# First attention layer of a language-model tower: position term by transposes, softmax per score bank, values copy on ScalarE, output bias added first

## The diff under test

The position term enters the score banks with `is_transpose=True` instead of as a plain product with the identity. The maximum is two instructions, one for each score bank, and each has its own count of `negmax0`; the exponentials count `p0` for each bank, ScalarE copies the keys between the two halves, and TensorE waits for each bank apart. The copy of the values moves from VectorE to ScalarE, behind the exponentials. The output bias `bo0` is added to all of `h` once, before the position stage, instead of per block after the residual; the centring of the expert weights moves ahead of the position stage too. VectorE's order within a step becomes: maxima, xhat, copy of the transposed probabilities, residual and statistics, normalisation.

```diff
@@ -266,7 +266,7 @@
             "tok_var", "tok_rstd", "tok_xhat", "tok_h", "const_ready", "vs_ones", "ln_stats", "ln_mv",
             "ln_var", "ln_rstd", "ln_xhat", "ln_xT_psum", "ln_xT", "q_psum", "q_all", "relw", "qn_even", "qn_odd", "pos_psum",
             "pos_first", "pos_second", "att0_in0", "att0_in1", "k0_psum", "k0", "v0_psum", "v0", "s0_psum", "negmax0", "p0",
-            "pT0_psum", "pT0", "rsum", "p0_normed", "oT0_psum", "oT0", "y0_psum", "y0_added", "h0", "stored",
+            "pT0_psum", "pT0", "rsum", "p0_normed", "oT0_psum", "oT0", "y0_psum", "h0_bias", "h0", "stored",
             "waited_pe", "waited_dve")
         g = sems
 
@@ -563,22 +563,28 @@
                         if later(b, 2):
                             act.wait_ge(g["y0_psum"], b - 1)
                         act.activation(oT0[:, v], bank[6].rearrange("p (t n) -> p t n", t=NT0), ACT.Copy).then_inc(g["oT0"], 1)
-                    if live(t, 0):
-                        act.wait_ge(g["k0_psum"], t + 1)
-                        if later(t, 2):
-                            act.wait_ge(g["s0_psum"], t - 1)
-                        act.activation(kTs[:, u], bank[0].rearrange("p (t n) -> p t n", t=NT0), ACT.Copy).then_inc(g["k0"], 1)
-                    if live(t, 1):
-                        b, v = t - 1, 1 - u
-                        act.wait_ge(g["negmax0"], b + 1)
-                        if later(b, 2):
-                            act.wait_ge(g["pT0_psum"], b - 1)
-                        for odd in range(2):
+                    for odd in range(2):
+                        if live(t, 1):
+                            b, v = t - 1, 1 - u
+                            act.wait_ge(g["negmax0"], 2 * b + odd + 1)
+                            if odd == 0 and later(b, 2):
+                                act.wait_ge(g["pT0_psum"], b - 1)
                             for tile in range(NT0):
                                 e = act.activation(probs[:, v, odd, tile, :], bank[2 + odd][:, tile * P:(tile + 1) * P],
                                                    ACT.Exp, bias=negmax[:, v, odd, tile:tile + 1],
                                                    accum_out=rsum[:, v, odd, tile:tile + 1])
-                        e.then_inc(g["p0"], 1)
+                            e.then_inc(g["p0"], 1)
+                        if odd == 0 and live(t, 0):
+                            act.wait_ge(g["k0_psum"], t + 1)
+                            if later(t, 2):
+                                act.wait_ge(g["s0_psum"], t - 1)
+                            act.activation(kTs[:, u], bank[0].rearrange("p (t n) -> p t n", t=NT0), ACT.Copy).then_inc(g["k0"], 1)
+                    if live(t, 1):
+                        b, v = t - 1, 1 - u
+                        act.wait_ge(g["v0_psum"], b + 1)
+                        if later(b, 2):
+                            act.wait_ge(g["oT0_psum"], b - 1)
+                        act.activation(vs[:, v], bank[1].rearrange("p (h e) -> p h e", h=H0), ACT.Copy).then_inc(g["v0"], 1)
                     if live(t, 4):
                         b = t - 4
                         act.wait_ge(g["ln_xT_psum"], NB + b + 1)
@@ -866,10 +872,6 @@
                         c, v = t - 1, 1 - u
                         dve.wait_ge(g["pos_psum"], c + 1)
                         dve.tensor_copy(posT[:, :, :, bass.ds(8 * c + 4, 4)], bank[2 * v + 1].rearrange("p (i h b) -> p b h i", i=4, h=H0)).then_inc(g["pos_second"], 1)
-                dve.wait_ge(g["q_all"], NG * NT0)
-                steps(dve, 1, pos)
-
-
                 dve.wait_ge(g["ld_moe0"], 128)
                 dve.tensor_reduce(centre[:, 0, :], w2m, AX.X, ALU.add)
                 link(dve.tensor_reduce(centre[:, 1, :], b2m[:], AX.X, ALU.add))
@@ -877,42 +879,47 @@
                 dve.tensor_tensor(w2m, w2m, centre[:, 0, :].unsqueeze(2).to_broadcast([P, E0, P]), ALU.subtract)
                 dve.tensor_tensor(b2m[:], b2m[:], centre[:, 1, :].unsqueeze(2).to_broadcast([P, E0, P]), ALU.subtract).then_inc(g["moe0_dve"], 1)
                 dve.wait_ge(g["moe0_dve"], 1)
-
                 dve.wait_ge(g["ld_att0"], 80)
+                dve.wait_ge(g["ln_mv"], NB)
+                dve.wait_ge(g["ln_xhat"], NB)
+                dve.tensor_tensor(h[:], h[:], bo0[:].unsqueeze(1).to_broadcast([P, NB, P]), ALU.add).then_inc(g["h0_bias"], 1)
+
+                dve.wait_ge(g["q_all"], NG * NT0)
+                steps(dve, 1, pos)
+
+
+                dve.wait_ge(g["ld_att0"], 80)
 
                 def att0(t, j, u):
+                    if live(t, 1):
+                        b, v = t - 1, 1 - u
+                        dve.wait_ge(g["s0_psum"], b + 1)
+                        for odd in range(2):
+                            dve.tensor_reduce(negmax[:, v, odd], bank[2 + odd].rearrange("p (t r) -> p t r", r=P), AX.X, ALU.max,
+                                              negate=True).then_inc(g["negmax0"], 1)
                     if live(t, 4):
                         ln_xhat(1, t - 4, u)
-                    if live(t, 1):
-                        b, v = t - 1, 1 - u
-                        dve.wait_ge(g["s0_psum"], b + 1)
-                        dve.tensor_reduce(negmax[:, v], psum[:, 2:4, :].rearrange("p a (t r) -> p a t r", r=P), AX.X, ALU.max,
-                                          negate=True).then_inc(g["negmax0"], 1)
                     if live(t, 2):
                         b, v = t - 2, u
                         dve.wait_ge(g["pT0_psum"], b + 1)
                         if later(b, 2):
                             dve.wait_ge(g["oT0_psum"], b - 1)
                         dve.tensor_copy(probsT[:, v].rearrange("p a t r -> p (a t r)"), psum[:, 4:6, :].rearrange("p a c -> p (a c)")).then_inc(g["pT0"], 1)
+                    if live(t, 3):
+                        b, v = t - 3, 1 - u
+                        dve.wait_ge(g["y0_psum"], b + 1)
+                        if not isinstance(t, int) or t < 5:
+                            dve.wait_ge(g["h0_bias"], 1)
+                        dve.tensor_tensor(h[:, b, :], h[:, b, :], bank[0][:, 0:P], ALU.add).then_inc(g["h0"], 1)
+                        dve.wait_ge(g["h0"], b + 1)
+                        ln_stats(1, b, v)
                     if live(t, 1):
                         b, v = t - 1, 1 - u
-                        dve.wait_ge(g["v0_psum"], b + 1)
-                        if later(b, 2):
-                            dve.wait_ge(g["oT0_psum"], b - 1)
-                        dve.tensor_copy(vs[:, v], bank[1].rearrange("p (h e) -> p h e", h=H0)).then_inc(g["v0"], 1)
-                        dve.wait_ge(g["p0"], b + 1)
+                        dve.wait_ge(g["p0"], 2 * b + 2)
                         dve.reciprocal(rsum[:, v], rsum[:, v]).then_inc(g["rsum"], 1)
                         dve.wait_ge(g["rsum"], b + 1)
                         dve.tensor_tensor(probs[:, v], probs[:, v], rsum[:, v].unsqueeze(3).to_broadcast([P, 2, NT0, P]),
                                           ALU.mult).then_inc(g["p0_normed"], 1)
-                    if live(t, 3):
-                        b, v = t - 3, 1 - u
-                        dve.wait_ge(g["y0_psum"], b + 1)
-                        dve.tensor_tensor(h[:, b, :], h[:, b, :], bank[0][:, 0:P], ALU.add).then_inc(g["y0_added"], 1)
-                        dve.wait_ge(g["y0_added"], b + 1)
-                        dve.tensor_tensor(h[:, b, :], h[:, b, :], bo0[:], ALU.add).then_inc(g["h0"], 1)
-                        dve.wait_ge(g["h0"], b + 1)
-                        ln_stats(1, b, v)
                 steps(dve, 4, att0)
 
 
@@ -1251,7 +1258,7 @@
 
                 def routing(first, end):
                     pe.wait_ge(g["ld_moe0"], 128)
-                    pe.wait_ge(g["p0"], NB)
+                    pe.wait_ge(g["p0"], 2 * NB)
                     pe.wait_ge(g["ln_xT"], NB + end)
                     for b in range(first, end):
                         last = pe.matmul(bank[2][:, b * E0:(b + 1) * E0], xT_all[:, b, :], wgm[:], start=True, stop=True)
@@ -1263,12 +1270,12 @@
                         b, v = t - 1, 1 - u
                         pe.wait_ge(g[f"att0_in{1 - u}"], 48 * (j + u))
                         pe.wait_ge(g["k0"], b + 1)
-                        if later(b, 1):
-                            pe.wait_ge(g["p0"], b)
                         for odd in range(2):
+                            if later(b, 1):
+                                pe.wait_ge(g["p0"], 2 * b + odd - 1)
                             for tile in range(NT0):
                                 pe.matmul(bank[2 + odd][:, tile * P:(tile + 1) * P], posTs[:, v, 2 * tile + odd, :], ident[:],
-                                          start=(tile == 0), stop=False, skip_group_check=True)
+                                          start=(tile == 0), stop=False, is_transpose=True, skip_group_check=True)
                         for tile in range(NT0):
```

(15 more changed lines are left out.)

## The computation

```python
h = h + _L0_attn_ref(_layernorm(h, axis=-1), L0_attn_Wq, L0_attn_Wkv, L0_attn_Wo, L0_attn_bo, L0_attn_rel_emb)
...
dots = jnp.einsum('bhnd,bhrd->bhnr', q, k) * SCALE
seq = jnp.arange(N)
dist = jnp.clip(seq[:, None] - seq[None, :], -MAX_POS_EMB, MAX_POS_EMB) + MAX_POS_EMB
rel = rel_emb[dist]
pos_attn = jnp.einsum('bhnd,nrd->bhnr', q, rel) * SCALE
attn = jax.nn.softmax(dots + pos_attn, axis=-1)
out = jnp.einsum('bhij,bhjd->bhid', attn, v)
out = out.transpose(0, 2, 1, 3).reshape(B, N, INNER)
return out @ Wo + bo
```

## Baseline

| what | us |
|---|---|
| median of 3 runs | 805.33 (804.63 to 806.17) |
| profiled execution, time | 804.17 |
| its span | 802.4 |
| TensorE matmul busy | 672.1 (84%) |
| VectorE busy | 585.3 (73%) |
| ScalarE busy | 420.9 (52%) |
| GpSimd busy | 215.5 (27%) |
| mean granted TensorE clock | 0.925 of full speed |
| L1270, position term into the score banks, matmul busy | 35.2 |
| L578, 128 exponentials, busy | 45.0 |
| L570, 16 keys copies, busy | 9.5 (596 ns each) |
| L902, 16 values copies, busy | 10.9 (681 ns each) |

### Its profile

The page is one execution under the profiler, slowest core; times in us unless marked ns, Lnnn a source line. Parts: engine busy times, 40 slices in busy tenths (PEclk is TensorE's granted clock), DMA queues, the critical chain, the costliest instruction groups (busy, mean ns, idle before and its releaser), DMA issues.

```text
span 802.4 us, 13939 instructions
## 1 busy us (share of the span) xinstructions
PE 672.1 (84%) x4138; PEld 546.2 (68%) x4138; DVE 585.3 (73%) x1293; ACT 420.9 (52%) x1231; POOL 215.5 (27%) x329
## 2 busy tenths in 40 slices
PE   2779789999978696706999899849888999999997
PEld 1439768888867585604777777726566788888885
DVE  5746556666653869994698998537776599888886
ACT  2258444454523657622555444325666667676673
POOL 1321000101010646754533443036761120000000
PEclk9999999999977889866999999857998999999999
DMA  6100223232250000000000000000000311112120
GB/s 211 25 1 0 86 87 128 86 115 97 85 211 1 0 1 0 1 0 0 1 2 0 1 0 0 1 0 2 0 1 1 87 48 60 47 52 64 41 66 13
DMA packets 26081, 32.59 MB, mean 41 GB/s; under 512 B 4277, under 2 KB 18736, under 8 KB 25776
## 3 DMA queue, kind: packets, MB, share of 16 engines
q1 hardware_dynamic: 26040, 32.08, 12.2%
HBM read 17.33 MB, written 1.11 MB: 23 GB/s over the span
## 4 chain that ended last, share of the span: by engine, by line
PE 46%; DVE 23%; issue 12%; POOL 8%; ACT 7%; DMA 1%; DVEq 1%; SPq 0%; POOLq 0%; ACTq 0%
ACT arena L578 4%; PE psum L1242 4%; PE psum L1591 4%; PE psum L1592 4%; PE psum L1593 4%; PE psum L1578 4%; PE psum L1580 3%; PE psum L1579 3%; PE psum L1270 3%; DVE arena L1028 2%; POOL big L445 2%; DVE arena L971 2%; PE psum L1420 2%; DVE big L1045 2%; PE psum L1370 2%
## 5 line engine op out<-in xcount | busy, mean ns | idle before, releaser
L734 ACT ACTIVATE arena<-psum,b1f 128x512 f32<-128x512 f32 x128 | 83.5, 682 | 51.6 <-PE psum L1580 48.0
L1140 DVE TENSOR_TENSOR big_r<-arena,big_r 128x512 fp32r<-128x512 f32 x128 | 88.9, 706 | 8.0 <-ACT big_r L739 4.2
L396 POOL TENSOR_TENSOR var_eps<-mv,eps 128x1 f32<-128x1 f32 x32 | 6.1, 192 | 193.2 <-DVE mv L808 193.2
L616 ACT ACTIVATE big<-big 128x128 f32<-128x128 f32 x128 | 37.7, 295 | 28.1 <-DVE big L966 28.1
L1591 PE MATMUL psum<-big_r 128*128 128x512 f32 x128 | 51.0, 399 | 1.3 <-DVE big_r L1140 1.3
L1578 PE MATMUL psum<-xT_all_r,big_r 128*128 (+1 forms) x128 | 51.0, 398 | 0.4 <-DVE arena L1100 0.4
L1580 PE MATMUL psum<-wm_r,big_r 128*128 (+1 forms) x128 | 50.6, 395 | 0.0
L1592 PE MATMUL psum<-big_r 128*128 128x512 f32 x128 | 50.6, 395 | 0.0
L1579 PE MATMUL psum<-xT_all_r,big_r 128*128 (+1 forms) x128 | 50.6, 395 | 0.0
L1593 PE MATMUL psum<-big_r 128*128 128x512 f32 x128 | 50.5, 395 | 0.0
L578 ACT ACTIVATE arena<-psum,arena 128x128 f32<-128x128 f32 x128 | 45.0, 380 | 9.2 <-DVE arena L889 8.7
(11 more groups left out here) (282 smaller groups left out, 1902.0 us busy)
## 6 DMA issues: line engine op xcount, KB each, us to landing
arena<-big SPq DMA_DIRECT2D x16, 512.0 KB, 3.2
arena<-gates_by_expert SPq DMA_DIRECT2D x32, 256.0 KB, 3.2
arena<-big SPq DMA_DIRECT2D x16, 256.0 KB, 2.7
big<-w1f_dram SPq DMA_DIRECT2D x1, 2048.0 KB
big<-w2f_dram SPq DMA_DIRECT2D x1, 2048.0 KB
arena<-xT_all SPq DMA_DIRECT2D x16, 64.0 KB, 1.8
out_dram<-arena SPq DMA_DIRECT2D x4, 256.0 KB, 3.6
wkv<-L_attn_Wkv_dram SPq DMA_DIRECT2D x1, 512.0 KB, 5.1
```

Of the source, the lines that this page charges most:

```text
L734: act.activation(hidf[:, f, :], bank[f], ACT.Gelu_apprx_tanh, bias=b1f[:, e, f:f + 1]).then_inc(g["hf"], 1)
L1140: dve.tensor_tensor(hid_lo[:, e % 2, f, :], hidf[:, f, :], f32(hid_hi[:, e % 2, f, :]), ALU.subtract).then_inc(g["hid_lo"], 1)
```

## Measured

The kernel now needs 3.3% less time.

The changed kernel takes 778.54 us (776.69 to 780.31, 4 runs), against 804.98 us of the kernel before, measured beside it: a ratio of 0.9671 (95% interval 0.9641 to 0.9700), 26.4 us less. The span of the profiled execution fell from 802.4 to 775.7 us, by 26.7 us.

What follows compares the result with a forecast made beforehand. VectorE's program order closed the 8.30 us block; after the change TensorE would bound it at 6.9. Savings of 18 (steady) + 4 (opening) + 1.5 (drain) - 1 (later start) = 22 us gave 783.5 us, between 778 and 792.

Steps and rivals of the forecast that it cites:

- TensorE becomes the bound: Steady blocks of the first attention layer: TensorE sets the pace at 6.9 us a block, against 8.30 before.
- 18 us from the steady blocks: First attention layer: thirteen steady blocks each save 1.4 us, together 18 us.
- 4 us from the two opening blocks: Opening of the first attention layer: two blocks, over 9 us apart at a lower clock, save about 2 us each.
- A start 1 us later: Position stage: centring (about 5.0 us) and bias add (about 2.4) exceed VectorE's free 5.92 us, delaying it about 1 us.
- 1 to 2 us from the drain: Drain of the first attention layer: VectorE no longer waits for rstd before it copies, saving 1 to 2 us.
- the danger that new waits would bring: TensorE: short waits lower its clock; half the blocks at 1.2 GHz, about 13.5 us each, end near 836 us; slower 0.04.
- the relief of VectorE: Steady blocks: VectorE gives up the values copy and one bias add and fills its wait, some 5.2 us a block.
- the shorter loop through two half maxima: Steady blocks: the loop through the scores, with half a maximum at 0.7 us, takes about 6.0 us with latencies.

## Afterwards

### Why the prediction was right, and where its terms were off

The forecast was 783.5 us, between 778 and 792; measured were 778.54 us, just inside its lower edge (two of the four executions lay below 778). The saving was put at 22 us and came to 26.4. That TensorE would become the bound of the steady blocks was right. Two terms of the sum were mis-sized: the steady blocks by 3.5 us too much, the drain by 7.5 us too little. That they partly cancelled is luck.

**Main cause.** Between the two profiles 14.5 us were saved in 13 steady blocks of the first attention, 4.3 in its opening and 9.05 in its drain (from the last block's scores to the experts' first product), and 0.85 lost ahead of it. Before the change two limits lay close together in the steady blocks: TensorE's own work of 7.9 us a block, and a loop of 8.3 us through VectorE's program order (maximum, exponentials, normalisation, residual, statistics, GpSimd's reciprocal root, xhat, which is the normalised tile of the next layer norm, next maximum). The change lowers both, by transposes in place of products and by VectorE's new order (maximum, then xhat, normalisation last), and neither alone does it. With only the transposes put in, the kernel before took 798.45 us (5.9 less), with only VectorE's new order 796.40 us (8.5 less; against 804.34 and 804.93 us beside them), with both 777.02 us (27.3 less than 804.34). 27.3 is nearly twice 5.9 + 8.5. The profiles show it in the steady blocks by themselves: 8.24 us a block before, 8.15 with the transposes alone (in mid-stage 8.29, against 8.30), 7.91 with the order alone, 6.95 with both, which over 13 blocks is 1.1 and 4.3 us saved by one and 16.7 by both. What the loop hung on is the place of xhat: with the transposes, and xhat alone moved behind the maximum, a block took 6.99 us and the kernel 784.58.

**TensorE becomes the bound: right.** The prediction said that the position term as eight transposes frees TensorE, that VectorE's reordering takes the waits out of its loop, and that TensorE then sets the pace. The chain of the kernel after consists of TensorE's matmuls alone, and putting the plain product back cost 15.0 us (793.58 against 778.54). The Trainium skill, "Perfetto Trace Analysis", section "Transposes", says that a logical transpose should be issued as one, since the engine can then skip the arithmetic; the trace agrees that it pays, 1.02 us for eight against 1.98 as products, but doesn't show by what. The Trainium skill, "TensorE: Matmul & The Clock Gate", section "Part 4: PE-mode transpose", says that transposes don't count as busy for the clock in the way that products do; the trace doesn't test that: 17 operations of a block are transposes in the changed kernel, about 2 of its 7.1 us, and the granted clock stayed at 1.00 from 110 to 203 us.

**18 us from the steady blocks: too much, 14.5 measured.** The block was priced at 6.9 us and took 7.13, and the one before at 8.30, from one pair of blocks, where the mean was 8.24; (0.23 + 0.06) x 13 = 3.8 us is what 13 x 1.4 = 18.2 us had too much. The eight position transposes took 1.02 us, not the 0.87 that eight transposes of the probabilities take and that was put in for them, and the output projection rose from 0.89 to 1.04 us behind the keys copy, which now stands between the exponentials of the two banks.

**4 us from the two opening blocks: right, 4.3 measured. A start 1 us later: right, 0.85 measured.** The centring and the bias add (2.29 us) overran VectorE's 5.92 us of free time by 1.4 us; the position stage started 0.9 us later.

**1 to 2 us from the drain: far too little, 9.05 measured.** The prediction counted only VectorE's wait for the root. Half clock stood in it only as the danger that new waits would bring, and not as something to win back, though the drain of the kernel before was already at 0.51 of full clock for 18.5 us, after TensorE had stood still for 2.21 and 1.49 us. With the new order the statistics of a block are finished before the last normalisation, its xhat is ready, one of the gaps goes and the other shrinks to 1.49 us, and the clock is 0.82. Of the 9.05 us, 5.2 are the same instructions in less time, at the other clock: routing products 5.72 to 3.07, two output projections 1.93 and 1.92 to 1.09 and 1.06, weighted values 1.98 to 1.09. No part carries it alone. In the kernel before, of which the drain is 28.6 us, the transposes alone leave 25.6, the order alone 22.9 and both 21.8; the last 2.2 us came with the other parts. The changed kernel has 19.6, with the plain product 20.5, with VectorE's old order 23.0. That the place of the normalisation matters is shown: with the transposes, xhat moved and the normalisation left early the drain is 24.4, with the normalisation last 21.8. These are one profile each, and how much of each figure is the clock of that one execution stays open.

**Maximum and counts for each bank apart, values copy on ScalarE, bias and centring first: no net effect.** The prediction gave the relief of VectorE (no values copy, one bias add less) and the shorter loop through two half maxima as part of why the loop opens. This part of its mechanism wasn't needed. The kernel before with only transposes and order took 777.02 us against 778.54; the intervals of the two ratios (0.9636 to 0.9699, 0.9641 to 0.9700) lie on each other. What these parts win in the opening and the drain (about 3 us) they lose at the start (0.8 us) and in the steady blocks (0.18 us x 13 = 2.3 us).

### What to carry to other kernels

When an engine is nearly full in a stage (here TensorE, 96.7 of 100 us), don't take it for the bound before the loops of the other engines are added up in program order: here a loop of 8.3 us hid behind 7.9 us of work, and a saving on either side alone gave less than a third of what both gave. Keep out of an engine's loop what waits for a slow side trip (statistics to GpSimd and back): moving xhat behind the maximum was, with the transposes, enough for the steady blocks, and moving the normalisation last shortened the drain from 24.4 to 21.8 us. Two of the change's five parts gave all of its gain; put in the smallest part that the loop asks for, and measure, before the others. At the end of a pipelined stage, look at the granted clock first: here, behind gaps of 2.21 and 1.49 us the work ran at 0.51 of full clock for 18.5 us, and with shorter gaps it won back 5.2 us by its speed alone.

### What the runs showed of the hardware that was not expected

GpSimd's power of a 128x1 tile took 0.55 us in every instance of the kernel before and up to 1.46 us in the kernel after, where VectorE's multiplication of two SBUF tiles runs beside it:

```profile
160.73 1.22 DVE L921 TENSOR_TENSOR arena<-arena 128x1024 f32<-128x1024 f32 x1
160.90 1.46 POOL L398 TENSOR_TENSOR rstd<-var_eps,minus_half 128x1 f32<-128x1 f32 x1
```

It ends at 162.36 us, 0.41 us after the multiplication. The Trainium skill, "SBUF — State Buffer", section "Who interferes with whom", says that a VectorE instruction with two SBUF inputs contends with a GpSimd instruction that reads SBUF; the trace agrees, 1.46 us beside the multiplication against 0.55 without it. It costs nothing here, since xhat needs the root only after the next maxima.

The drop of the clock around a stage's start isn't the same in each kernel or execution. In three of the eight profiles (VectorE's old order, the order alone, xhat moved only) the clock also fell in the query products ahead of the position stage, to 0.66 from 50 to 60 us; in the other five it was 1.00. In two of the three, where that code is the same as in the kernel before, the first scores came 2.8 us later. Why it falls in some and not in others wasn't found, and with one profile each it can't be said whether it belongs to those kernels. That the clock differs between executions of one kernel is shown: with the order alone the profiled execution had a mean granted clock of 0.920 and took 798.05 us, the three others 0.928 to 0.931 and 795.28 to 796.49. So the 2.8 us can't be carried over from the profile to that kernel's median.
